# A two-layer graph kernel: a new order of steps, norms' roots moved between engines in the last pair, biases ahead of their products

## The edit

The tables of times are new, so the order of steps differs on every engine. Some of it, read from the order that the tables give:

- First pair, TensorE before: `W_TURN, V0, V1, M0.0, M0.5, TP0.0, M0.2, SELECT0, M0.1, SQ0, TP0.1, SELECT1`. After: `V0, M0.0, V1, TP0.0, M0.1, M0.2, SELECT0, TP0.1, M0.5, SELECT1, SQ0`; `W_TURN` (a transpose of a weight, which needs the identity matrix) comes after `M0.4`. ScalarE evicts in the same order; its `FIRST` copy of the first graph stands right behind `M0.2` where it stood behind `M0.1`.
- Middle pairs: TensorE's list has four steps moved by one to three places (`U1, M1.2, SQ1, M1.3` and their neighbours); VectorE's has the `EXT` of the second graph together at the end, `VARO` and `TABLE1.1` earlier; GpSimd's has `ZPART` and `YO` at the end.

In the last pair the two roots go from GpSimd (add, then a power) to ScalarE (a square root, its table loaded ahead) and VectorE (a reciprocal). In all pairs the biases of `M2`, `GA` and `GB` are one product that starts the sum before the wait for the step's input, and `MSG` runs by parts of `m2`, each with its own wait.

```diff
+LATE = (..., "OUT", "ROOTH", "ROOTO")
 def m2_product(q, c, past):
-                pe.wait_ge(emptied, through(later(past, pool_step(q, "M1"))))
+                empty(past)
+                o = pool_ps[:, c:c + H * P].rearrange("p (h n) -> p h n", h=H)
+                pe.matmul(o, ones_p[:], b_parts[:, 4 * D:6 * D].unsqueeze(1).to_broadcast([P, H, 2 * D]),
+                          start=True, stop=False)
+                pe.wait_ge(emptied, through(pool_step(q, "M1")))
                 for nh in range(H):
-                    pe.matmul(o, m1_t[:, nh * P:(nh + 1) * P], w2_s[:], start=True, stop=False)
-                    i = pe.matmul(o, ones_p[:], b_parts[:, 4 * D:6 * D], start=False, stop=True)
+                    i = pe.matmul(o[:, nh, :], m1_t[:, nh * P:(nh + 1) * P], w2_s[:], start=False, stop=(nh == H - 1))
 def message(q, c, past):
-                pe.wait_ge(m2_rest, q(2, 2))
-                for half in range(H):
-                    for n, part in enumerate(parts):
+                for n, part in enumerate(parts):
+                    if n:
+                        pe.wait_ge(m2_rest, q(2, n))
+                    for half in range(H):
 def gates(q, c, past, t0):
-                pe.wait_ge(emptied, through(later(past, pool_step(q, "MSG"))))
+                empty(past)
+                pe.matmul(o, ones_p[:], b_parts[:, 0:4 * D].unsqueeze(1).to_broadcast([P, 2, 4 * D]),
+                          start=True, stop=False)
+                pe.wait_ge(emptied, through(pool_step(q, "MSG")))
 def h_squares(q):
+                if q.j == NPAIR - 1:
+                    act.activation(blank[:, 1:2], blank[:, 0:1], ACT.Sqrt)
                 act.wait_ge(y_h_s, q(1, 1))
                 act.activation(squares_h[:], y_h[:], ACT.Square, scale=D ** -0.5).then_inc(squares_h_s, 1)
+                if q.j == NPAIR - 1:
+                    act.wait_ge(var_h_s, q(1, 1))
+                    act.activation(stats_h[:, 1, :], stats_h[:, 0, :], ACT.Sqrt, bias=eps_col[:]).then_inc(root_h_s, 1)
 def o_squares(q):
+                # the same two additions, for stats_o
+            def last_root(q, root_s, root, inverse):
+                dve.wait_ge(root_s, q(2, 1))
+                dve.reciprocal(inverse, root).then_inc(root_s, 1)
```

More of the change, by code:

```diff
@@ L70 @@
 POOL_STEPS = {
[18 rows of a table removed]
+    ("W_GRU", 0, 0): (-596.86, -494.76, -487.87), ("W_TURN", 0, 0): (-584.54, -549.41, -566.47),
[16 rows of a table added]
 }
 SELECT_STEPS = {
[L91 to L94, removed]
@@ L95 @@
-    ("SELECT", 0, 8): (-490.57, -488.04, -477.09), ("SELECT", 0, 9): (-484.73, -486.49, -473.72),
-    ("SELECT", 0, 10): (-480.42, -483.20, -469.48), ("SELECT", 0, 11): (-476.73, -478.67, -466.13),
-    ("SELECT", 0, 12): (-473.79, -473.74, -429.07),
+    ("SELECT", 0, 0): (-538.18, -582.13, -534.61), ("SELECT", 0, 1): (-535.08, -578.32, -531.84),
+    ("SELECT", 0, 2): (-534.11, -569.53, -530.33), ("SELECT", 0, 3): (-530.97, -556.93, -524.16),
+    ("SELECT", 0, 4): (-529.98, -548.76, -520.32), ("SELECT", 0, 5): (-526.73, -544.82, -513.13),
@@ L98 @@
+    ("SELECT", 0, 6): (-520.65, -531.79, -510.48), ("SELECT", 0, 7): (-518.36, -522.57, -505.50),
+    ("SELECT", 0, 8): (-516.38, -521.57, -500.58), ("SELECT", 0, 9): (-510.98, -517.03, -497.07),
+    ("SELECT", 0, 10): (-507.78, -510.94, -485.75), ("SELECT", 0, 11): (-506.29, -510.03, -480.56),
+    ("SELECT", 0, 12): (-501.55, -502.18, -475.28),
 }
 ACT_STEPS = {
-    ("FIRST", 0, 0): (-511.79, -545.22, -506.01), ("STD", 0, 0): (-503.48, -532.38, -516.62),
-    ("STD", 1, 0): (-494.81, -485.64, -471.97), ("FIRST", 1, 0): (-493.97, -499.88, -480.52),
@@ L102 @@
-    ("LOG", 0, 0): (-484.04, -487.90, -470.08), ("SQH", 0, 0): (-460.39, -459.41, -390.60),
-    ("NEW", 0, 0): (-419.07, -425.73, -255.61), ("SQO", 0, 0): (-347.25, -368.12, -86.01),
+    ("FIRST", 0, 0): (-538.72, -584.09, -535.78), ("STD", 0, 0): (-534.12, -547.42, -544.42),
+    ("STD", 1, 0): (-521.85, -536.82, -489.57), ("FIRST", 1, 0): (-521.50, -529.08, -508.39),
+    ("LOG", 0, 0): (-512.12, -508.28, -498.54), ("SQH", 0, 0): (-489.79, -484.66, -448.65),
+    ("NEW", 0, 0): (-446.10, -446.97, -129.17), ("SQO", 0, 0): (-374.17, -393.16, -120.09),
@@ L104 @@
 }
 VECTOR_STEPS = {
[L106 to L126, removed]
+    ("CENTRE_W", 0, 0): (-648.30, -552.68, -439.66), ("TABLE", 0, 1): (-567.21, -682.12, -565.43),
+    ("TABLE", 0, 2): (-554.08, -651.85, -555.73), ("TABLE", 0, 3): (-552.52, -619.52, -554.36),
@@ new lines @@
+    ("TABLE", 0, 4): (-550.58, -618.90, -552.13), ("TABLE", 1, 1): (-549.01, -618.00, -540.86),
+    ("TABLE", 1, 2): (-541.69, -614.95, -538.25), ("FOLD", 0, 1): (-537.39, -593.40, -534.01),
+    ("FOLD", 0, 2): (-536.16, -593.10, -533.21), ("TABLE", 1, 3): (-535.26, -606.78, -537.97),
+    ("FOLD", 0, 3): (-535.02, -584.23, -532.57), ("FOLD", 0, 4): (-534.71, -578.00, -529.98),
+    ("TABLE", 1, 4): (-534.52, -585.66, -536.80), ("FOLD", 0, 5): (-534.35, -573.50, -526.47),
+    ("FOLD", 0, 6): (-534.02, -568.66, -525.05), ("FOLD", 0, 7): (-533.11, -565.55, -520.56),
@@ new lines @@
+    ("FOLD", 0, 8): (-531.99, -561.87, -518.43), ("FOLD", 0, 9): (-531.22, -560.61, -516.55),
+    ("FOLD", 0, 10): (-530.59, -556.30, -515.36), ("FOLD", 0, 11): (-530.37, -556.21, -515.30),
+    ("FOLD", 0, 12): (-525.43, -548.60, -511.62), ("EXT", 0, 0): (-523.40, -542.96, -509.63),
+    ("FOLD", 1, 1): (-521.81, -541.24, -508.95), ("FOLD", 1, 2): (-520.69, -539.22, -507.96),
+    ("EXT", 0, 1): (-517.86, -540.51, -507.31), ("FOLD", 1, 3): (-516.36, -530.75, -503.37),
+    ("FOLD", 1, 4): (-511.56, -523.54, -498.03), ("FOLD", 1, 5): (-509.95, -518.88, -496.90),
@@ new lines @@
+    ("FOLD", 1, 6): (-509.75, -518.28, -495.35), ("FOLD", 1, 7): (-509.48, -513.16, -493.90),
+    ("FOLD", 1, 8): (-507.94, -510.41, -490.28), ("FOLD", 1, 9): (-507.81, -510.04, -487.69),
+    ("FOLD", 1, 10): (-507.65, -510.03, -486.16), ("FOLD", 1, 11): (-506.20, -508.18, -481.62),
+    ("FOLD", 1, 12): (-502.34, -503.12, -481.45), ("EXT", 1, 0): (-500.90, -501.33, -480.04),
+    ("EXT", 1, 1): (-499.73, -500.22, -479.27), ("VARH", 0, 0): (-489.14, -486.32, -451.60),
+    ("JOIN", 0, 0): (-458.39, -608.24, -510.81), ("CENTRE", 0, 0): (-403.56, -413.09, -273.60),
@@ L127 @@
+    ("CENTRE", 0, 1): (-393.97, -399.18, -245.95), ("VARO", 0, 0): (-373.54, -393.52, -245.15),
 }
 GPSIMD_STEPS = {
[L129 to L132, removed]
@@ L133 @@
-    ("AMP", 0, 0): (-466.06, -467.39, -440.70), ("ATT", 0, 0): (-465.78, -464.27, -428.87),
[4 rows of a table removed]
-    ("MINUS", 0, 0): (-412.99, -418.72, -341.82), ("PLUS", 0, 0): (-410.02, -424.62, -292.61),
-    ("ZPART", 0, 0): (-389.50, -407.89, -284.18), ("YO", 0, 0): (-388.98, -392.20, -270.38),
-    ("ROOTO", 0, 0): (-329.35, -357.20, -210.26), ("OUT", 0, 0): (-326.77, -330.76, -143.86),
+    ("BIAS", 0, 0): (-616.24, -667.69, -693.44), ("NARROW", 0, 0): (-591.27, -709.10, -589.70),
+    ("NARROW", 1, 0): (-587.19, -592.46, -584.18), ("STAT", 0, 0): (-534.73, -584.98, -545.29),
@@ new lines @@
+    ("STAT", 0, 1): (-531.97, -557.44, -535.36), ("STAT", 1, 0): (-525.39, -521.62, -510.50),
+    ("STAT", 1, 1): (-522.36, -499.08, -507.92), ("RATT", 0, 0): (-511.50, -492.79, -482.54),
+    ("ATT", 0, 0): (-490.60, -490.43, -466.17), ("AMP", 0, 0): (-488.77, -492.57, -467.95),
[4 rows of a table added]
+    ("MINUS", 0, 0): (-434.28, -434.95, -360.10), ("PLUS", 0, 0): (-433.79, -436.85, -313.12),
+    ("ZPART", 0, 0): (-416.78, -431.06, -330.42), ("YO", 0, 0): (-415.60, -421.88, -295.01),
+    ("ROOTO", 0, 0): (-365.09, -391.55, -228.60), ("OUT", 0, 0): (-354.93, -356.22, -212.40),
@@ L141 @@
 }
 SYNC_STEPS = {
-    ("LOAD_ADJ", 0, 0): (-446.93, -501.22, -414.12), ("LOAD_ADJ", 1, 0): (-425.06, -437.25, -411.62),
-    ("LOAD_X", 0, 0): (-406.10, -520.14, -379.86), ("LOAD_X", 1, 0): (-378.16, -440.19, -370.73),
-    ("STORE", 0, 0): (-137.71, -145.80, -137.11),
+    ("LOAD_ADJ", 0, 0): (-484.30, -578.52, -478.09), ("LOAD_ADJ", 1, 0): (-479.74, -494.33, -454.75),
+    ("LOAD_X", 0, 0): (-454.76, -564.05, -452.31), ("LOAD_X", 1, 0): (-442.33, -460.60, -359.57),
+    ("STORE", 0, 0): (-194.94, -232.40, -99.17),
@@ L177, in in_order @@
     return [(n, Pair(j)) for n, j in sorted(pairs, key=lambda p: place(*p))]
-LATE = ("AMP", "ATT", "YPART", "YH", "H", "M2R", "MINUS", "PLUS", "ZPART", "RH", "NARG", "YO", "OUT")
+LATE = ("AMP", "ATT", "YPART", "YH", "H", "M2R", "MINUS", "PLUS", "ZPART", "RH", "NARG", "YO", "OUT",
+        "ROOTH", "ROOTO")
 def late(n, q):
@@ L732, in m2_product @@
             def m2_product(q, c, past):
-                pe.wait_ge(emptied, through(later(past, pool_step(q, "M1"))))
+                empty(past)
                 if q.j == 0:
                     pe.wait_ge(bias_ld, 3 * 16)
+                o = pool_ps[:, c:c + H * P].rearrange("p (h n) -> p h n", h=H)
+                pe.matmul(o, ones_p[:], b_parts[:, 4 * D:6 * D].unsqueeze(1).to_broadcast([P, H, 2 * D]),
```

(26 more changed lines are left out.)

## The program it belongs to

```python
# layer 0: principal neighbourhood aggregation, then a norm over the features
h_mod = concat(x_i, x_j) @ W_pre + b_pre                  # for every pair of nodes
mean, mx, mn, std = statistics of h_mod over each node's neighbours
m = concat([mean, mx, mn, std])
amp, att = m * (log_deg / 4.86), m * (4.86 / log_deg)
x = layernorm(x + concat([x, m, amp, att]) @ W_post + b_post)
# layer 1: messages and a gated update, then a norm over the features
m = relu(relu(x @ W1 + b1) @ W2 + b2)
msg = relu(adj @ m)
r, z = sigmoid(...), sigmoid(...)                         # of msg @ W_ih + b_ih and x @ W_hh + b_hh
n = tanh(i_n + r * h_n)
x = layernorm(x + (1 - z) * n + z * x)
```

## The kernel as it stood

| | |
|---|---|
| time, median of 3 | 651.09 us |
| profiled execution, time / span | 652.27 / 650.5 us |
| mean granted TensorE clock | 0.986 |
| busy: TensorE / VectorE / ScalarE / GpSimd | 598.6 / 588.4 / 478.4 / 376.8 us |
| chain that ended last: TensorE / ScalarE / issue / VectorE | 70 / 11 / 8 / 8% |

### One profiled run, no edit

The page is one execution under the profiler, slowest core; times in us unless marked ns, Lnnn a source line. Parts: engine busy times, 40 slices in busy tenths (PEclk is TensorE's granted clock), DMA queues, the critical chain, the costliest instruction groups (busy, mean ns, idle before and its releaser), DMA issues.

```text
span 650.5 us, 16435 instructions
## 1 busy us (share of the span) xinstructions
PE 598.6 (92%) x5733; PEld 410.2 (63%) x5733; DVE 588.4 (90%) x696; ACT 478.4 (74%) x979; POOL 376.8 (58%) x671
## 2 busy tenths in 40 slices
PE   7888999999999999999999999999999999998892
PEld 4565667666666666676666666666666666675541
DVE  4899999999999999999999999999999999999943
ACT  3666676778787878878787877878787786885721
POOL 3714547555565765657575565758566565757351
PEclk7999999999999999999999999999999999999997
DMA  3200101000010101001010100101010100000000
GB/s 101 75 22 3 37 6 38 6 22 22 3 38 13 39 6 30 21 3 46 5 47 5 30 22 17 30 6 47 5 30 7 36 18 6 15 2 10 1 17 17
DMA packets 22844, 14.64 MB, mean 23 GB/s; under 512 B 12266, under 2 KB 22636, under 8 KB 22764
## 3 DMA queue, kind: packets, MB, share of 16 engines
q1 hardware_dynamic: 22602, 13.56, 7.5%
q10 hardware_dynamic: 162, 0.03, 0.0%
HBM read 11.49 MB, written 2.10 MB: 21 GB/s over the span
## 4 chain that ended last, share of the span: by engine, by line
PE 70%; ACT 11%; issue 8%; DVE 8%; DMA 1%; POOL 0%; SPq 0%; POOLq 0%; ACTq 0%; DVEq 0%
PE main_ps L669 28%; DVE ext L1059 7%; PE pool_ps L660 7%; PE pool_ps L648 6%; PE pool_ps L770 5%; PE pool_ps L619 4%; PE pool_ps L707 3%; PE pool_ps L709 3%; PE pool_ps L708 3%; ACT onehot L894 2%; ACT L965 2%; PE pool_ps L753 1%; PE pool_ps L638 1%; PE pool_ps L636 1%; PE pool_ps L728 1%
## 5 line engine op out<-in xcount | busy, mean ns | idle before, releaser
L1059 DVE TENSOR_TENSOR ext<-main_ps,ext 128x1024 f32<-128x1024 f32 x384 | 469.5, 1223 | 33.9 <-PE main_ps L669 16.1
L669 PE MATMUL main_ps<-onehot,tab_t 32*128 32x256 f32 x3328 | 243.8, 403 | 13.7 <-DVE ext L1059 5.7
L669 PEld LDWEIGHTS main_ps<-onehot,tab_t 32*128 32x128 f32 x3328 | 149.7, 184 | 74.0 <-DVE ext L1059 47.8
L894 ACT ACTIVATE onehot<-pool_ps,mbias 128x512 f32<-128x512 f32 (+1 forms) x224 | 145.7, 654 | 35.5 <-PE pool_ps L660 34.1
L660 PE MATMUL pool_ps<-adjt_all,match 128*128 128x256 bf16 x448 | 87.8, 278 | 11.3 <-ACT u_p L910 5.8
L845 ACT ACTIVATE tab_t<-pool_ps 128x512 f32<-128x512 f32 (+1 forms) x128 | 65.8, 514 | 28.5 <-PE pool_ps L648 27.4
L648 PE MATMUL pool_ps<-ident,table 128*128 128x128 f32 x416 | 71.1, 285 | 7.7 <-ACT ms_t L845 5.1
L1071 DVE TENSOR_TENSOR table<-table,c_val 128x104 f32<-128x104 f32 (+3 forms) x128 | 71.7, 561 | 5.2 <-ACT c_val L845 4.9
L660 PEld LDWEIGHTS pool_ps<-adjt_all,match 128*128 128x128 bf16 x448 | 32.9, 97 | 60.3 <-ACT onehot L894 25.5
L648 PEld LDWEIGHTS pool_ps<-ident,table 128*128 128x128 f32 x416 | 46.5, 141 | 29.4 <-ACT onehot L894 15.4
L492 POOL TENSOR_TENSOR r_h<-n_parts,rz 128x256 f32<-128x256 f32 x15 | 11.2, 748 | 72.6 <-ACT n_parts L944 72.6
(11 more groups left out here) (153 smaller groups left out, 957.6 us busy)
## 6 DMA issues: line engine op xcount, KB each, us to landing
adj_f<-in_adj_tr SPq DMA_DIRECT2D x32, 256.0 KB, 2.8
x_t<-in_x_tr SPq DMA_DIRECT2D x32, 64.0 KB, 2.5
out<-y_out SPq DMA_DIRECT2D x32, 64.0 KB, 1.9
match<-in_match SPq DMA_DIRECT2D x1, 448.0 KB, 3.6
w_ext<-in_w_post SPq DMA_DIRECT2D x2, 48.0 KB
w_ms<-in_w_post SPq DMA_DIRECT2D x2, 48.0 KB
ident<-in_ident SPq DMA_DIRECT2D x1, 64.0 KB, 3.3
w_s<-in_w SPq DMA_DIRECT2D x4, 16.0 KB, 2.0
```

The lines of the kernel that those rows point to most:

```text
L669: return pe.matmul(main_ps[:, at:at + N], tab_t[b][rows, i * P:(i + 1) * P], onehot[i // 2][rows, t * N:(t + 1) * N], start=True, stop=True)
L894: act.activation(onehot[d][:, 0:n], pool_ps[:, c:c + n], ACT.Relu, bias=mbias[:]).then_inc(emptied, 1)
L1059: dve.tensor_tensor(ext[b][:], main_ps[:, c:c + 2 * BANK], ext[b][:], ALU.max).then_inc(folded, 1)
```

## On the chip

Run time went up by 1.3%.

The changed kernel takes 660.15 us (median of 4 runs, 658.56 to 660.34), the kernel before 651.16 us in the same runs: ratio 1.0129, 95% interval 1.0113 to 1.0144. The profiled execution has a span of 658.4 us.

What follows compares the result with a forecast made beforehand. Three stretches were taken to count: the start before the first fold, a middle with VectorE and TensorE nearly always busy, and a tail of one chain across all engines. 651.1 - 2.2 (start) - 1.4 (tail) = 647.5 us, range 644.3 to 650.3.

Steps and rivals of the forecast that it cites:

- With the value product first, that wait comes off the table's chain: Start: TensorE's 1.83 us wait for the identity matrix leaves the table's chain; the start was to save 2.2 us, at most 3.0.
- VectorE, once folding, has few gaps: Start: no fold runs before 18.32 us, and from then on VectorE was taken to have few gaps.
- The rival that was named: Middle: new order holds VectorE up 0.4 us more in each of 14 pairs, giving 653.1 us; chance of slower 0.07.
- the 3 us that the prediction allowed: Middle: moved steps change no work, so zero change, give or take 3 us over all pairs.
- The tail was put at 1.4 us: Tail: 0.85 us saved by the last root, about 0.5 by biases ahead, messages by part and two shorter gates.
- The last root's stretch: Tail, end of variance to output's product: 1.59 us falls to about 0.75 (an estimate), saving 0.85.

## Review

### Why the prediction was wrong

It forecast 647.5 us (644.3 to 650.3); the changed kernel took 660.15 against 651.16.

**The main cause: TensorE's clock, to which the prediction gave no term.** The new order opens waits for TensorE in the first pair: 3.29 us for GpSimd's conversion of the second graph, and at 36 to 39 us 1.28 for ScalarE and 1.53 for a fold. In the changed kernel's trace TensorE is busy for 1.19 of the 4 us from 36 to 40, and from 40 to 48 us its granted clock is 0.50, 1.2 GHz and not 2.4; a select takes 2.09 us and not 1.15, and VectorE waits for it. With the same order, and products of zeros put into these three waits, the clock was whole from 36 us to the tail and the kernel took 653.61 us: 6.5 of the 9.0 us are gone (1.0026 of the kernel before in the same runs, and not 1.0129) with no step moved and no wait shortened. About 4.1 of that lies ahead of the second pair's first fold (6.43 us behind the kernel before; 2.29 with the waits filled). Most of the rest, some 2.7 us of the profiled spans, lies in the last pair, where nothing was filled: the clock fell there in the changed kernel and didn't in the filled one. Six traces have that pair's order, all with the same waits of 1.08 and 1.81 us; the three in which the clock fell take 35.4 to 35.6 us from a late fold to the end, the other three 32.8 to 32.9. So half clock costs 2.7 us there at equal waits, but whether it falls isn't settled by the waits alone, and that it stayed whole in the filled kernel isn't shown to come of the filling. The Trainium skill (TensorE: Matmul & The Clock Gate, What's actually happening) says that the gate is set by how busy TensorE has been recently, and that activity is what releases it. The rows of the first pair agree: 1.19 of 4 us busy and a fall, 3.95 of 4 with the zeros and none; those of the last pair don't decide it.

**"With the value product first, that wait comes off the table's chain": right, and worth nothing in the end.** I took 2.2 us, 3.0 at most, and the first fold came 4.2 us earlier. The step that failed is the next one: that a lead at the first fold is a lead at the end, because "VectorE, once folding, has few gaps". That was so in the kernel before, where VectorE is busy for about 3.5 us or more of every 4 from 20 to 48 us; in the changed kernel it is busy for 2.18 of the 4 us from 20 to 24, and for 1.92 of those from 44 to 48. At the fourth fold 0.5 us of the lead was left. The order that starts the first graph sooner also puts a match tile of the second graph ahead of the third select, and the conversion that this tile needs stands on GpSimd behind the bias rows. With that conversion alone put ahead of the bias rows the kernel took 656.99 us; 4.0 us more went later in the first pair, between fold 11 of the first graph and the first fold of the second (below).

**The rival that was named had the right side and the wrong place.** It was that the new middle order holds VectorE up by 0.4 us in each of 14 pairs, 5.6 in all, for 653.1 us. The middle order costs 1.0 us over those pairs (6.43 us behind at the first fold of the second pair, 7.43 at that of the last), within the 3 us that the prediction allowed. What was never priced was the clock, and the first pair behind its first fold. A row of the kernel before had shown it: a select of 2.09 us at 14 us, which is what it takes at half clock (0.50 from 12 to 16 us); it was read as a length.

**The code was as good as forecast, or better.** The tail was put at 1.4 us. With all tables of before and the new code alone the kernel took 649.36 us (ratio 0.9952, 0.9935 to 0.9968), and its tail is 2.0 us shorter. The last root's stretch went from 1.59 to 0.65 us: 0.94 gained where 0.85 was forecast, from a new stretch of 0.75 us for which the prediction named no rows. In the changed kernel the half clock in the last pair takes most of the tail's gain back: from the start of the last fold to the end 31.83 us, before 32.29.

**What stays open.** Against the same code in the old order, the new order with filled waits still costs 653.61 - 649.36 = 4.3 us, with the clock whole but from 32 to 36 us. The starts of the folds put about 3.6 of it in the first pair, and there in one place: at fold 11 of the first graph the kernel with filled waits is 1.79 us ahead of the kernel before, two folds on, at the first of the second graph, 2.57 behind (the changed kernel: 0.68 ahead and 3.35 behind). Three things lie between them in rows, and none was tried alone with the clock kept whole: the select of fold 12 behind five more steps of TensorE; the centring of the weights beside a GpSimd conversion (below); and, with the waits filled, the zeros, which hold the next select back by some 1.3 us. Moving the conversion and the centring together gave 656.21 us, where 648.5 to 651.5 was expected, with the clock at half in the last pair in its trace; so they aren't the whole. Putting the first pair's times of before into the changed tables gave 675.65 us, which showed no more than that one pair's order doesn't fit the next pair's.

### What to carry to other kernels

A lead at the first step of a pipeline is not a gain until it has come through the fill: follow it, step by step, to where the steady state begins. Before an order of steps is changed, look for each engine's in-order waits on work that another engine does late, and then ask what TensorE's clock does behind them; two waits of 1.3 and 1.5 us were followed here by some 10 us at half clock. Products of zeros in such waits are a cheap test of that, since they leave the order as it is; they can hold a step back (here a select, by 1.3 us), so a gain that shows in spite of them speaks for the clock.

### What the runs showed of the hardware that was not expected

The clock fell behind short waits. No single wait at 36 to 39 us was over 1.6 us, and the fall lasted about 10 us (selects of 2.09 us at 39.33 and 44.10, of 1.16 at 49.02). In the last pair the same two waits, 1.08 and 1.81 us, were followed by 0.85 us a row in three traces and by 0.49 in three others.

VectorE waited for GpSimd over operands in SBUF. In the changed kernel the two centring operations that run beside a GpSimd conversion take 1.22 and 1.19 us, and each ends about 0.2 us after a conversion does. In the kernel with the centring later, GpSimd has no conversion under way, and the same operation takes 0.36 us. From the timelines of GpSimd and VectorE of the changed kernel:

```profile
34.43 2.15 POOL L1302 TENSOR_TENSOR adjt_all<-adj_f,zero 128x512 bf16<-128x512 f32 x2
...
34.46 1.22 DVE L1156 SCALAR_TENSOR_TENSOR w_ext<-w_mean,w_ext 128x192 f32<-128x192 f32 x1
35.60 1.19 DVE L1156 SCALAR_TENSOR_TENSOR w_ms<-w_mean,w_ms 128x192 f32<-128x192 f32 x1
```

From VectorE's timeline with the centring later:

```profile
39.62 0.36 DVE L1156 SCALAR_TENSOR_TENSOR w_ext<-w_mean,w_ext 128x192 f32<-128x192 f32 x1
```

Moving a conversion shows the same from the other side. With the second graph's conversion put ahead of the bias rows, it runs while VectorE builds the table, and six of the table's steps take 3.79 us and not the 2.95 of the changed kernel. From VectorE's timeline of the changed kernel, then the timelines of VectorE and GpSimd with the conversion moved:

```profile
7.03 2.95 DVE L1089 TENSOR_TENSOR table<-table,c_val 128x104 f32<-128x104 f32 x6 [2.69 <-ACT c_val L852]
...
7.61 3.79 DVE L1089 TENSOR_TENSOR table<-table,c_val 128x104 f32<-128x104 f32 x6 [3.26 <-ACT c_val L852]
...
8.26 1.04 POOL L1302 TENSOR_TENSOR adjt_all<-adj_f,zero 128x512 bf16<-128x512 f32 x1 [2.08 <-DMA adj_f<-in_adj_tr]
```

The Trainium skill (SBUF — State Buffer, Who interferes with whom) says that a VectorE instruction with two inputs in SBUF contends with a GpSimd instruction that reads SBUF, and that the order of issue decides which of the two blocks. These rows agree: 1.22 us beside the conversion, 0.36 without. The folds, which take one input from PSUM, kept their 1.2 us throughout.
